# Fourteen waits for TensorE's progress between the 33 gathers of a tile

### Which function is being tuned?

```python
# attention layer
hs = h[src]                                   # the gather
a = hs @ Ws.T + h[dst] @ Wd.T + emb_rel[etype] @ Wr.T
e = leaky_relu((a @ attn_fc2_w.T)[:, 0], 0.01)
w = exp(e - segment_max(e, dst)[dst])
agg = segment_sum((w / segment_sum(w, dst)[dst])[:, None] * hs, dst)
x = layernorm(x + where(deg > 0, agg, h) + h @ loop_weight)
# two convolution steps, for W_r, W_sl, W_el of each
self_msg = where(in_deg == 0, h @ W_el, h @ W_sl)
h = rrelu(segment_sum((rel_embed[rel_id] + h[src]) @ W_r, dst) * norm + self_msg)
# out
x = layernorm(x + h)
```

### What does the change do?

From tile 3 on, GpSimd waits before 14 of the 33 gathers of tile t until TensorE has reached a certain point: batches 2, 3, 4 and 6 and the node product of tile t-2, then the two short products of the softmax, the first, second, third and last marks of the weighted sums, the last score term and batches 0 and 1, these counted in the loop turn of tile t-1. The gathers, their order and the two waits at the tile's start stay.

```diff
+        def keep_step(pool, t, c):
+            if c == 0:
+                pool.wait_ge(s("pb"), seq("cnt", t - 2, 2) + 1)
+            if c == 2:
+                pool.wait_ge(s("pb"), seq("cnt", t - 2, 3) + 1)
+            if c == 4:
+                pool.wait_ge(s("pb"), seq("cnt", t - 2, 4) + 1)
+            if c == 6:
+                pool.wait_ge(s("pb"), seq("cnt", t - 2, 6) + 1)
+            if c == 8:
+                pool.wait_ge(s("nm"), t - 1)
+            if c == 10:
+                pool.wait_ge(s("th_ps"), t)
+            if c == 12:
+                pool.wait_ge(s("cf_ps"), t)
+            if c == 15:
+                pool.wait_ge(s("acc_c"), NAC * (t - 1) + 1)
+            if c == 17:
+                pool.wait_ge(s("acc_c"), NAC * (t - 1) + 2)
+            if c == 19:
+                pool.wait_ge(s("acc_c"), NAC * (t - 1) + 3)
+            if c == 22:
+                pool.wait_ge(s("acc_c"), NAC * t)
+            if c == 25:
+                pool.wait_ge(s("pb"), seq("dr", t, QK - 1) + 1)
+            if c == 28:
+                pool.wait_ge(s("pb"), seq("cnt", t - 1, 0) + 1)
+            if c == 31:
+                pool.wait_ge(s("pb"), seq("cnt", t - 1, 1) + 1)
+
         def pool_fast(pool):
...
                 if t >= 2:
                     pool.wait_ge(s("acc_c"), NAC * (t - 1))
                 for c in range(C):
+                    if t >= 3:
+                        keep_step(pool, t, c)
                     pool.indirect_dma_start(
                         out=rows[:, q, c, :], out_offset=None, in_=rows0,
```

### Where does the old version spend its time?

The page is one execution under the profiler, slowest core; times in us unless marked ns, Lnnn a source line. Parts: engine busy times, 40 slices in busy tenths (PEclk is TensorE's granted clock), DMA queues, the critical chain, the costliest instruction groups (busy, mean ns, idle before and its releaser), DMA issues. The chain is left out here.

```text
span 2725.0 us, 44262 instructions
## 1 busy us (share of the span) xinstructions
PE 2153.8 (79%) x15636; PEld 1609.9 (59%) x15636; DVE 1971.6 (72%) x4330; ACT 1219.8 (45%) x3215; POOL 1589.5 (58%) x1672
## 2 busy tenths in 40 slices
PE   0466676767677787787887878888888889999998
PEld 0355565655555555565655655566656536888887
DVE  5788888988888888888888888878778452333333
ACT  1255565565555565564564555555545441000000
POOL 6767777777777777777777777777777000000000
PEclk7688888888878898897999999989899999999999
DMA  8545555656555665665766667667666435666664
GB/s 225 172 116 167 172 159 160 195 150 188 179 171 176 185 191 169 203 186 179 220 182 199 213 185 215 202 199 226 196 209 209 142 108 181 212 213 212 214 214 156
DMA packets 265971, 507.43 MB, mean 186 GB/s; under 512 B 106240, under 2 KB 203832, under 8 KB 245921
## 3 DMA queue, kind: packets, MB, share of 16 engines
q1 hardware_dynamic: 197394, 383.10, 43.1%
q0 software_dynamic: 53600, 114.17, 16.9%
q10 hardware_dynamic: 14752, 7.26, 1.0%
HBM read 406.54 MB, written 97.84 MB: 185 GB/s over the span
## 5 line engine op out<-in xcount | busy, mean ns | idle before, releaser
L602 POOL DMA_INDIRECT arena<-rows,srcw x1617 | 1539.5, 952 | 512.7 <-issue 491.5
L1170 DVE TENSOR_TENSOR arena<-bank,idx 128x2000 bf16<-128x2000 bf16 (+3 forms) x700 | 561.5, 853 | 89.7 <-PE pair L848 87.5
L848 PE MATMUL pair<-arena 128*128 128x250 bf16 x2500 | 344.9, 286 | 285.5 <-DVE arena L1170 275.8
L624 ACT ACTIVATE arena<-pair 99x264 f32<-99x264 f32 (+2 forms) x410 | 282.0, 713 | 564.3 <-PE pair L848 430.6
L726 ACT ACTIVATE arena<-arena,wexp 128x125 f32<-128x125 bf16 x1650 | 483.3, 385 | 1.6
L861 PE MATMUL bank<-arena 125*128 125x500 bf16 (+1 forms) x1950 | 461.0, 385 | 16.0 <-DMA arena<-counts 13.5
L848 PEld LDWEIGHTS pair<-arena 128*128 128x128 bf16 x2500 | 243.6, 102 | 374.6 <-DVE arena L1170 313.1
L927 PE MATMUL bank<-arena 128*125 128x130 f32 x3300 | 454.0, 295 | 0.0
L927 PEld LDWEIGHTS bank<-arena 128*125 128x125 f32 x3300 | 418.0, 200 | 28.6
L1016 PE MATMUL pair<-arena 125*125 125x384 bf16 x2500 | 414.8, 326 | 0.0
L1016 PEld LDWEIGHTS pair<-arena 125*125 125x125 bf16 x2500 | 340.9, 136 | 66.1 <-issue 0.4
(11 more groups left out here) (243 smaller groups left out, 2017.5 us busy)
## 6 DMA issues: line engine op xcount, KB each, us to landing
arena<-counts SPq DMA_DIRECT2D x104, 812.5 KB, 4.5
counts<-arena SPq DMA_DIRECT2D x50, 1562.5 KB
arena<-counts SPq DMA_DIRECT2D x112, 500.0 KB, 3.7
arena<-dst SPq DMA_DIRECT2D x50, 1056.0 KB
arena<-etype SPq DMA_DIRECT2D x50, 1056.0 KB
arena<-rows,srcw POOLq DMA_INDIRECT x1617
arena<-counts SPq DMA_DIRECT2D x11, 750.0 KB, 4.4
arena<-counts SPq DMA_DIRECT2D x23, 250.0 KB, 2.8
```

What stands on the lines that cost most here:

```text
L602: pool.indirect_dma_start(out=rows[:, q, c, :], out_offset=None, in_=rows0, in_offset=bass.IndirectOffsetOnAxis(ap=srcw[:, q, c:c + 1], ax ...
L624: act.activation(o, i, ACT.Copy).then_inc(s("ev"), 1)
L848: r = pe.matmul(group_of(n, gi), ohl[:, sl, gi * GC + c, :], ohm[:, sl, gi * GC + c, :], start=(c == 0), stop=(c == GC - 1))
L1170: return v.tensor_tensor(hot_.rearrange("p c (j t) -> p c j t", t=2), iotap[:, 0:w].rearrange("p (j t) -> p j t", t=2)[:, None, :, :].broa ...
```

### How fast was the old version?

| | before |
|---|---|
| time, median of 3 runs | 2725.33 us |
| the profiled execution: time, span | 2726.95 us, 2725.0 us |
| PE (matmul) busy | 2153.8 us, 79% |
| DVE busy | 1971.6 us, 72% |
| ACT busy | 1219.8 us, 45% |
| POOL busy | 1589.5 us, 58% |
| DMA moved | 507.43 MB, 186 GB/s |
| granted TensorE clock | 0.905 of full speed |

### What was expected?

The prediction took GpSimd's gathers, 41.3 us per tile, to bound most of the tile loop. A hold at tile 3 of 11.1 us plus 2 us, about 13 us, added to 2725 us gave 2738 us, range 2729 to 2747.

### Faster or slower?

The edit cost 0.54% of the run time.

With the waits the kernel took 2737.39 us (median of 9 runs, 2734.63 to 2744.07), against 2723.4 us before (median of 10 runs, 2721.13 to 2726.72). The ratio is 1.0054, 95% interval 1.0044 to 1.0065: 14.0 us slower. The profiled execution has a span of 2738.1 us.

A forecast was written before the change was run, and what follows sets the result against it.

The forecast's parts named there:

- a hold of 13 us: At tile 3's gathers: new waits delay GpSimd 11.1 us, then 2 us more, about 13 us, passed on to the end.
- GpSimd sets the pace: Through most of the tile loop: 33 gathers, each about 0.95 us with 0.30 us behind it, make about 41.3 us per tile.
- an early lead is worth its full length: Early tiles, 39.6 against 41.3 us: lead cut about 13 us, row waits begin near tile 5, not 13; GpSimd never catches up.
- The second part of the hold: At tile 3's ninth gather: it waits for tile 1's node product, ending at 196.4 us, 2 us more.
- The first part: At tile 3's first gather: it waits for tile 1's third batch, ending at 184.45 us, 11.1 us later.
- the waits themselves cost nothing: At gathers with waits: the wait instructions should cost nothing, the gap staying 0.30 us as elsewhere.
- The signals also came as early as forecast: In the GpSimd-bound part: each signal comes some 8 us or more before its gather, so nothing is held.
- The way to the other side: Late in the loop: spread gathers free transfers, VectorE's 31.8 us stretch waits after 1700 us go, giving 2706 us; faster 5%.

### Why was the prediction right?

**The main cause.** GpSimd's gathers set the pace of the tile loop up to tile 38, and the new waits held GpSimd once, at tile 3, for 14.0 us; the kernel became 14.0 us slower (2737.39 against 2723.4 us). With the waits at tile 3 alone it was 12.2 us slower, with a hold of 5.9 us at tile 8 it was 5.1 us slower, with no hold (waits from tile 13 on) 0.7 us faster, which is no difference, and with one hold of 22.1 us at tile 3 it was 21.1 us slower. The time follows the hold, and not the number of waits (658, 14, 588, 518 and 1). The forecast added a hold of 13 us to the 2725 us known then. That its 2738 us came within 1 us of the measured time is in part luck: the kernel before took 2723.4 us over more runs, and the hold was 1 us longer, and the two offset each other.

**That GpSimd sets the pace was read rightly.** Each of its gathers takes 0.95 us with 0.30 us behind it; 33 make 41.3 us. Before, VectorE took up tiles 15 and 22 at 713.3 and 1002.2 us, after at 727.01 and 1016.00 us: 41.3 us per tile both times, with VectorE waiting some 3 us for gathered rows. The prediction said "through most of the tile loop"; in the kernel before, the 24 tiles at which VectorE waited for rows all lie between tiles 13 and 38, and for the last 11 tiles it did not hold. "GpSimd busy 58%" on the page hides this twice: the share is of a span whose last 600 us have no gathers, and the 0.30 us between gathers, for which the profile names no engine, are not counted as busy. Beside this, the Trainium skill says on its page "DMA: Bandwidth & Descriptors", section "SWDGE vs HWDGE vs iDMA", that GpSimd's own cores compute the descriptors of the transfers it issues. That fits a cost of GpSimd's per gather; the traces show the constant step of 1.25 us, and not what it consists of.

**That an early lead is worth its full length was the core of the forecast, and it held.** Before tile 13 the tiles took 39.6 us, less than the 41.3 us of their gathers. They could because GpSimd had started tile 3's gathers 20 us before VectorE reached tile 2. Taking 14 us of that lead away changes nothing at tiles 3 and 4. VectorE first waited for rows at tile 5, where the prediction put it, instead of tile 13, and the lag then grew tile by tile to 14.3 us at tile 13.

**The second part of the hold was put at the wrong gather.** The prediction let the first gather wait for the third batch of tile 1, 11.1 us, and the ninth for that tile's node product, 2 us. The first part measured 11.9 us. The second part came earlier: the third gather waited 2.0 us for the fourth batch and the fifth 0.2 us for the next, after which the ninth (197.90 us) came later than the node product (which ended at 195.49 + 0.91 = 196.4 us) and was not held. The three products in TensorE's timeline after:

```profile
183.12 1.85 PE L880 MATMUL pair<-arena 128*128 128x250 bf16 x8 [6.49 <-DVE arena L1202]
188.93 1.03 PE L880 MATMUL pair<-arena 128*128 128x250 bf16 x8
...
195.49 0.91 PE L919 MATMUL pair<-wall,nT 128*125 128x384 f32 x2 [1.06 <-ACT nT L704]
```

The prediction set only the first and the ninth gather beside their signals. Before, the fourth batch ended at 188.97 + 1.03 = 190.0 us, and by the prediction's own count the third gather would have been ready at 184.45 + 2.5 = 186.95 us: a wait of 3 us, and a hold of 14.2 us in all. The first part came out longer partly because a gather does not start at the recorded end of the product it waits for: the third batch ended at 183.12 + 1.85 = 184.97 us and the gather began at 185.75 us, 0.8 us later. (The third gather, at 190.24 us, came only 0.3 us behind the recorded end of the fourth batch; the profile puts it down to the small product right behind that batch, L865, while the code waits for the batch.) The terms of the sum were 11 + 2 us where 11.9 + 2.0 + 0.2 us were measured, so the wrong place cost the forecast only 1 us, which is luck: had the third and fifth gathers been held longer, the node product would have given no sign of it.

**That the waits themselves cost nothing held.** With the waits in 37 tiles but no hold the kernel took 2723.85 us against 2724.59 us. In the trace after, a gather that has a wait still has 0.30 or 0.31 us before it, but for the three held at tile 3. The signals also came as early as forecast, some 8 us before their gathers: at tile 22 the fourth batch of tile 20 ended at 967.55 us, and the third gather, which waits for it, began at 975.78 us.

**The way to the other side did not open.** Spread gathers might have freed transfers for the tables of counts, on which TensorE's stretches depend. VectorE's waits for the stretches after 1700 us were 31.8 us before. After, from 1700 to 2150 us (total us, times, longest):

```profile
DVE arena L1315 <- PE bank L893: 32.0, 11, 4.5
```

Nothing was freed, and the gathers had not been spread differently: from tile 4 on GpSimd issues them evenly over the tile in both kernels, and waits that are met in time change no gather's place.

### What carries over to other kernels?

An engine whose work per turn equals the period of the loop, and for whose results the others wait, sets the pace even when the page shows it 58% busy; count its step from start to start, over the part of the span where it works. In such a loop a lead gained in the first turns was worth about its full length at the end (a hold of 5.9 us cost 5.1 us, one of 14.0 us cost 14.0 and 12.2 us in two kernels, and one of 22.1 us cost 21.1 us), because it was used up on the way: a wait that seems to stand beside the critical path in its own turn can be paid many turns later. To see what a throttling wait costs, look only for holds longer than the usual gap and add them up; waits that are met in time were free here.

### What was unexpected of the hardware?

GpSimd's gathers keep their step of 1.25 us almost unchanged beside all that the other engines do in this kernel: from tile 3 on, every step of the kernel before lies between 1.24 and 1.56 us. While VectorE ran three comparisons of 128x4224 in 6.88 us without a pause, the gathers of the kernel before went on at 0.94 to 0.95 us with the same gaps:

```profile
1009.60 0.95 POOL L602 DMA_INDIRECT arena<-rows,srcw  x1 [0.30 <-issue]
1009.95 6.88 DVE L1147 TENSOR_TENSOR arena<-arena,bank 128x4224 bf16<-128x4224 int16 x3
1010.85 0.95 POOL L602 DMA_INDIRECT arena<-rows,srcw  x1 [0.30 <-issue]
1012.10 0.94 POOL L602 DMA_INDIRECT arena<-rows,srcw  x1 [0.30 <-issue]
1013.35 0.95 POOL L602 DMA_INDIRECT arena<-rows,srcw  x1 [0.31 <-issue]
```

The Trainium skill, page "SBUF — State Buffer", section "SBUF: two separate sides", warns that some fast modes of VectorE, which use two ports, lock GpSimd out while it writes its descriptors. These comparisons, which read one of their operands from a bank of PSUM, show no such stall in this stretch. It is no test of the warning, since no trace here shows whether they ran in such a mode.
